# The alignment's choices moved from VectorE to TensorE and ScalarE, in a perceiver, state-space and expert kernel

## What was changed

The minima of a chunk are kept. TensorE forms, with unit matrices and their negatives, the differences "up less minimum" and "left less diagonal" in PSUM; ScalarE takes their signs; TensorE adds the signs with weights 1 and 1/4; ScalarE takes the sign of that sum; TensorE adds column number, tie and move into the values whose running maximum VectorE takes from PSUM; TensorE subtracts neighbours and ScalarE writes the steps. The last columns go to the next block of partitions by a TensorE product with a shifted unit matrix and a ScalarE operation, two rows at a time. Eight weight pieces run beside the alignment in one PSUM bank, one per two chunks; nine run beside the walk back. Their loads and stores are issued by SyncE, and the second product of a piece takes rounded operands.

```diff
# VectorE
-                    def choices(c):
-                        q = do(v.tensor_tensor(qk[:, :, :], up, left, ALU.is_gt))
-                        r = do(v.tensor_tensor(rk[:, :, :], up, diag, ALU.is_ge))
-                        a = do(v.tensor_tensor(ak[:, :, :], diag, left, ALU.is_le))
...
-                            for g in range(BLOCKS - 1):
-                                row = do(v.tensor_copy(R[32 * g + 32:32 * g + 64, (c + 1) * CHUNK + 1:(c + 2) * CHUNK + 1, 0:1],
-                                                       R[32 * g:32 * g + 32, c * CHUNK + 1:(c + 1) * CHUNK + 1, BI:BI + 1]))
-                        moves = choices(c)
+                    def largest(c):
+                        v.wait_ge(b_enter, c + 1)
+                        if c >= 2:
+                            v.wait_ge(b_dn, c - 1)
+                        v.tensor_tensor_scan(Nk[:, c % 2].rearrange("p c i -> p (c i)"), mk[:, :, :].rearrange("p c i -> p (c i)"),
+                                             p_enter[c % 2][:, 0:CHUNK * (BI + 1)], 0.0, ALU.mult, ALU.max).then_inc(b_max, 1)
...
                         for u in range(CHUNK):
                             s = c * CHUNK + u
+                            if s:
+                                v.wait_ge(b_row, s)
+                            if c and u % 2 == 0:
+                                v.wait_ge(b_edge, 2 * (c - 1) + u // 2 + 1)
+                            v.tensor_tensor(m1[:, c % 2, u, :], R[:, s, 0:BI], R[:, s, 1:BI + 1], ALU.min).then_inc(b_min, 1)
+                            v.wait_ge(b_min, s + 1)
+                            v.tensor_tensor_scan(R[:, s + 1, 1:BI + 1], m1[:, c % 2, u, :], Dk[:, s, :], R[:, s + 1, 0:1],
+                                                 ALU.min, ALU.add).then_inc(b_row, 1)
+                            if u == 1 and c >= 3:
+                                largest(c - 3)
# ScalarE
+                    for c in range(CHUNKS + 4):
+                        if c < CHUNKS - 1:
+                            edge(c, 0)
+                        if 2 <= c < CHUNKS + 2:
+                            move(c - 2)
+                        if c < CHUNKS - 1:
+                            edge(c, 1)
+                        if 1 <= c < CHUNKS + 1:
+                            sign(c - 1)
+                        if c >= 4:
+                            steps_out(c - 4)
+                        if c % 2 == 0 and c // 2 < EARLY:
+                            upper_piece(c // 2)
+                        if c % 2 == 1 and c // 2 < EARLY:
+                            lower_piece(c // 2)
+                    for i in range(EARLY, PIECES + 1):
                         if i < PIECES:
+                            upper_piece(i)
+                        if i > EARLY:
                             lower_piece(i - 1)
# TensorE
+                    def shift(c, h):
+                        s = c * CHUNK + 2 * h
+                        pe.wait_ge(b_row, s + 2)
+                        wait(pe, b_edge, 2 * c + h)
+                        pe.matmul(p_edge[:, 2 * h:2 * h + 2], lhsT=down32[:, :],
+                                  rhs=R[:, s + 1:s + 3, BI:BI + 1].rearrange("p c o -> p (c o)"),
+                                  start=True, stop=True).then_inc(b_shift, 1)
+
+                    def up_less_low(c):
+                        if c >= 2:
+                            pe.wait_ge(b_sign, c - 1)
+                        to = p_diff[c % 2][:, 0:CHUNK * BI].rearrange("p (c i) -> p c i", i=BI)
+                        pe.matmul(to, lhsT=ident[:, :], rhs=R[:, c * CHUNK + 1:c * CHUNK + 1 + CHUNK, 0:BI], start=True, stop=False)
+                        pe.matmul(to, lhsT=nident[:, :], rhs=m1[:, c % 2], start=False, stop=True)
...
+                    for c in range(CHUNKS + 4):
+                        if c < CHUNKS - 1:
+                            shift(c, 0)
+                        if 2 <= c < CHUNKS + 2:
+                            rank(c - 2)
+                        if 1 <= c < CHUNKS + 1:
+                            if c == CHUNKS:
+                                pe.wait_ge(b_row, CHUNKS * CHUNK)
+                            up_less_low(c - 1)
+                        if c < CHUNKS - 1:
+                            shift(c, 1)
+                        if 2 <= c < CHUNKS + 2:
+                            enter(c - 2)
+                        if 1 <= c < CHUNKS + 1:
+                            left_less_diag(c - 1)
+                        if 2 <= c < CHUNKS + 2:
+                            carry(c - 2)
+                        if c >= 4:
+                            differences(c - 4)
+                        if c % 2 == 0 and c // 2 < EARLY:
+                            piece_diff(c // 2)
+                    for i in range(EARLY, PIECES):
+                        piece_diff(i)
```

## The computation

```python
def _dtw_cost(D):                       # D: 64 x 256 distances of one of 32 batches
    row0 = jnp.cumsum(D[0])
    def row_step(prev_row, d_row):
        first = d_row[0] + prev_row[0]
        def col_step(left, inp):
            d_ij, up, diag = inp
            r = d_ij + jnp.minimum(jnp.minimum(up, left), diag)
            return (r, r)
        ...
def _backtrack(R, T1, T2):              # from the last cell back to the first
    def step(carry, _):
        ...
        choice = jnp.argmin(jnp.stack([cd, cu, cl]))
        ni = jnp.where(choice <= 1, i - 1, i)
        nj = jnp.where((choice == 0) | (choice == 2), j - 1, j)
        ...
x = x + _L0_xattn_ref(ctx_1024, _layernorm(x, axis=-1))
x = x + _L0_attn_ref(_layernorm(x, axis=-1), L0_attn_W_in, ...)
x = x + _L0_ffn_ref(_layernorm(x, axis=-1), L0_ffn_gate_W, ...)
```

## The kernel as it stood

| | |
|---|---|
| time, median of 3 runs | 910.07 us (906.29 to 910.88) |
| profiled execution | 906.74 us, span 905.0 us |
| PE / PEld busy | 739.8 us (82%) / 579.5 us (64%) |
| DVE busy | 653.4 us (72%) |
| ACT / POOL busy | 367.1 us (41%) / 464.3 us (51%) |
| mean granted TensorE clock | 0.881 of full |

### One profiled run, no edit

The page is one execution under the profiler, slowest core; times in us unless marked ns, Lnnn a source line. Parts: engine busy times, 40 slices in busy tenths (PEclk is TensorE's granted clock), DMA queues, the critical chain, the costliest instruction groups (busy, mean ns, idle before and its releaser), DMA issues.

```text
span 905.0 us, 15542 instructions
## 1 busy us (share of the span) xinstructions
PE 739.8 (82%) x5454; PEld 579.5 (64%) x5454; DVE 653.4 (72%) x1528; ACT 367.1 (41%) x672; POOL 464.3 (51%) x381
## 2 busy tenths in 40 slices
PE   4997633003785599999999999999999978898998
PEld 3773211002475477888888888888888757777877
DVE  5554999998594399998888888888888562525242
ACT  3663312000442344455454454545544334435342
POOL 4000000000020169999999999999999543334353
PEclk9998866556775699999999999999999977979799
DMA  6658923000930011111111111111111302022130
GB/s 188 194 159 186 267 61 110 12 9 3 288 105 1 12 48 37 47 48 37 47 48 37 47 45 40 47 37 48 48 36 37 106 2 93 31 88 72 46 118 24
DMA packets 76269, 65.74 MB, mean 73 GB/s; under 512 B 22906, under 2 KB 61827, under 8 KB 76195
## 3 DMA queue, kind: packets, MB, share of 16 engines
q1 hardware_dynamic: 65170, 56.23, 21.2%
q10 hardware_dynamic: 11024, 8.55, 3.1%
HBM read 55.07 MB, written 8.45 MB: 70 GB/s over the span
## 4 chain that ended last, share of the span: by engine, by line
PE 49%; DVE 10%; POOL 7%; issue 5%; ACT 3%; DMA 0%; POOLq 0%; DVEq 0%; SPq 0%; ACTq 0%
PE bank L1025 11%; PE bank L877 8%; PE bank L879 8%; PE bank L878 8%; PE bank L1012 4%; PE bank L989 3%; PE bank L1001 2%; POOL d_hh_low L1376 2%; POOL d_yg L1341 1%; PE bank L1093 1%; PE bank L1097 1%; POOL d_M L1332 1%; DVE d_acc L1545 1%; POOL d_steps L1320 1%; DVE bn L1389 1%
## 5 line engine op out<-in xcount | busy, mean ns | idle before, releaser
L1545 DVE SCALAR_TENSOR_TENSOR d_acc<-bank,cw,d_acc 128x504 f32<-128x504 f32 (+2 forms) x192 | 140.9, 734 | 51.5 <-ACT d_acc L1203 46.5
L1320 POOL TENSOR_TENSOR d_steps<-d_da_s,tri 128x1024 fp32r<-128x1024 f32 x64 | 123.2, 1926 | 39.4 <-DVE d_da_s L1469 39.4
L1332 POOL TENSOR_TENSOR d_M<-d_decay,d_G 128x512 f32<-128x512 f32 x64 | 105.4, 1647 | 50.3 <-ACT d_decay L1216 47.5
L1025 PE MATMUL bank<-w_out,d_yg 128*128 128x256 f32 x512 | 127.6, 392 | 1.0 <-POOL d_yg L1341 1.0
L877 PE MATMUL bank<-d_XT,w_in 128*128 128x512 f32 x264 | 118.0, 447 | 4.0 <-DVE d_acc L1545 4.0
L1376 POOL TENSOR_TENSOR d_hh_low<-d_hg,d_hh_up 128x256 fp32r<-128x256 f32 x72 | 58.5, 834 | 106.3 <-ACT d_hh_up L1299 99.3
L1311 POOL MEMSET d_gate<- 128x4 f32 x2 | 0.1, 112 | 211.8 <-POOLq L299 211.8
L878 PE MATMUL bank<-d_XT_low,w_in 128*128 128x512 f32 x264 | 105.6, 400 | 0.0
L1025 PEld LDWEIGHTS bank<-w_out,d_yg 128*128 128x128 f32 x512 | 92.0, 189 | 15.8 <-POOL d_yg L1341 1.7
L879 PE MATMUL bank<-d_XT,d_w_tile 128*128 128x512 f32 x256 | 101.3, 396 | 0.0
L1203 ACT ACTIVATE d_acc<-bank,cb,cw 128x512 f32<-128x512 f32 x64 | 49.9, 780 | 114.5 <-PE bank L879 114.5
(11 more groups left out here) (246 smaller groups left out, 1710.9 us busy)
## 6 DMA issues: line engine op xcount, KB each, us to landing
cr<-in_ctx_dram SPq DMA_DIRECT2D x32, 512.0 KB, 4.8
d_w_tile<-w_low SPq DMA_DIRECT2D x64, 256.0 KB, 2.6
d_gates<-gate_rows SPq DMA_DIRECT2D x32, 256.0 KB, 4.9
cr<-in_L_attn_W_in_dram ACTq DMA_DIRECT2D x16, 256.0 KB, 5.3
w_low<-cr ACTq DMA_DIRECT2D x16, 256.0 KB, 4.7
X<-in_x_dram SPq DMA_DIRECT2D x4, 512.0 KB, 6.4
distances<-a_ds SPq DMA_DIRECT2D x16, 128.0 KB, 3.4
Dk<-distances SPq DMA_DIRECT2D x16, 128.0 KB, 4.7
```

The costliest lines, as they stand in the source:

```text
L1025: mm = pe.matmul((p_o0, p_o1)[t // 2][:, D * (t % 2):D * (t % 2) + D], lhsT=yg[:, k % 2, P * t:P * t + P], rhs=w_out[:, c, :], start=(c == ...
L1320: pool.tensor_tensor(steps[:, k % 2], da_s[:, g, :, 2 * c:2 * c + 2].rearrange("p q (h o) -> p q h o", o=1).broadcast_to([P, 2 * GT, 2, T] ...
L1332: pool.tensor_tensor(M[:, k % 2], decay[:, k % 2], G[:, g].rearrange("p q (o t) -> p q o t", o=1).broadcast_to([P, GT, 2, T]), ALU.mult).t ...
L1545: ins = v.scalar_tensor_tensor(a, p_x[:, :].rearrange(AL, t=T)[:, :, 0:T - back], cw[:, c, i:i + 1], a, ALU.mult, ALU.add)
```

## On the chip

Slower: a run takes 5.8% more time than it did.

| | before | after |
|---|---|---|
| time, median | 908.18 us (4 runs, 901.54 to 910.88) | 961.01 us (4 runs, 957.02 to 961.79) |
| ratio | | 1.0584, interval 1.0516 to 1.0652 |
| profiled execution, span | 906.74 us, 905.0 us | 960.36 us, 958.6 us |

A forecast was written before the change was run, and what follows sets the result against it. TensorE was to replace VectorE as the limit of a chunk, at 4.1 us for 5.36: 24 us saved over 19 chunks, about 2 us lost at the last chunk, 1 us allowed at the start; net 23 us less, 887 us (874 to 903).

The forecast's parts named there:

- The path over TensorE and ScalarE to the next chunk's first column has two rows of slack and shows only when it queues behind a weight piece.: Alignment, from a pair's second row to the next chunk's first column: two rows of slack, no separate time charged.
- TensorE becomes the limit of a chunk, 4.1 us.: Alignment chunks: TensorE's 4.0 us exceeds VectorE's 3.2 us; 4.1 us taken per chunk, against 5.36 us before.
- 0.45 us for an f32 product of 256 columns: TensorE's work in an alignment chunk: four such products at 0.45 us each, 1.8 us of the 4.0 us.
- the 24 us expected: Alignment: saving over 19 chunks, 19 x (5.36 - 4.1) = 24 us.
- The last chunk's longer chain costs about 2 us: End of the alignment: the chain over three engines costs about 2 us more than the VectorE instructions it replaces.
- An earlier arrival of the first distances gives back 1 us.: Kernel start: first distances no longer share the transfers' start with the weight pieces; 1 us allowed.
- Nine pieces beside the walk back cost nothing.: Walk back: nine weight pieces at about 3 us each, 27 us, fit beside its 32 us at no cost.
- The strongest way to the other side: TensorE at half clock, 933 us.: Alignment: semaphore waits halve TensorE's clock, 4.0 us becomes some 6.5 us, kernel about 933 us; slower given 0.07.

## Looking back

### Why the prediction was wrong

**The main cause.** The kernel was forecast to be 23 us faster and became 53 us slower. In the changed kernel the block edges run through ScalarE, whose queue also holds the weight pieces. Before the copy of each lower piece from the third on, ScalarE waited for a store which SyncE issued behind look-ups that ScalarE had released one instruction earlier: 38.3 us in six waits within the alignment, five of 5.3 us and a first one of 11.7 us, which a slow load on SyncE had lengthened. The edges stood behind them, TensorE's products behind the edges, VectorE's rows behind the products, and the alignment went from 98.4 to 145.9 us. With four buffers for the lower pieces in place of two, and nothing else changed, the kernel took 915.12 us and not 961.01: 46 of the 53 us. With the store issued ahead of the look-ups, and two buffers, it took 931.66 us. The same kind of wait stood on ScalarE before the change, here between 84 and 181 us (total, times, longest):

```profile
ACT cr L639 <- DMA w_low<-cr: 14.2, 8, 5.6
```

It cost nothing there, since nothing of VectorE's chain hung on ScalarE: VectorE worked 94.1 of 99 us between 82 and 181 us.

By the Trainium skill, "PSUM — Partial Sum Buffer", section "Engine vs sequencer instructions", the queue of ScalarE is strictly first in, first out, and TensorE's products start and complete in program order. This trace agrees: TensorE's shift had ended at 118.8 us, yet the edge made from it began at 130.17, only after the copy at 129.68, before which ScalarE had idled 11.67 us.

**"The path over TensorE and ScalarE to the next chunk's first column has two rows of slack and shows only when it queues behind a weight piece."** This is the step that failed. It named the place and put its price at nothing. The slack was counted against the duration of the instructions ahead in the queue, not against the transfers on which they wait. Two rows are 1.3 us and an edge takes 0.26 us; the piece ahead of it waited 5.3 to 11.7 us.

**"TensorE becomes the limit of a chunk, 4.1 us."** Wrong, though the sum of its work was about right: 4.0 us had been forecast, and with four lower buffers and three of minima TensorE was busy for 7.35 us of the 9.22 us of two chunks (148.16 to 157.38), 3.7 us for each. One term of it was luck. The 0.45 us for an f32 product of 256 columns was the mean duration of one record, of which such a product has two that overlap; from one such product to the next it came to 0.43 us at full clock (136.54 to 136.97).

But the sum of an engine's work did not set the chunk. With no piece beside the alignment a chunk took 4.69 us at full clock, with VectorE working 3.0 us of it (idle 1.69 us at each start) and TensorE 72% busy. Neither engine was full. VectorE's first row waited for a product that TensorE does only behind the shift of the last row of the chunk before, so the two took turns. With pieces and four lower buffers the mean was 4.99 us (12 chunks, from a first row at 118.92 to one at 178.80 us), against 5.36 before. So of the 24 us expected only (5.36 - 4.99) x 19 = 7 us existed. A third buffer of minima, added to the four, took the wait for the product away and brought one for TensorE's differences and one for the edge: a chunk of 4.6 us and an alignment 5.1 us shorter, but 913.39 against 915.12 us, which is within the noise. Which single hand-over is worth the most stays open: putting the carry ahead of the product gave 910.72 us and a chunk no shorter, because the running maximum then waited for the differences.

**"The last chunk's longer chain costs about 2 us."** Mis-sized: 5.5 us. From the last row to the first look-up went 8.7 us before and 14.2 us after, with two waits of the running maximum (2.45 and 1.46 us) and 2.8 us for the last table transfer, which had been hidden before.

**"An earlier arrival of the first distances gives back 1 us."** Right by itself, 1.8 us, but ScalarE stood 7.1 us before the first raw piece, now issued behind the distances, and the third chunk's start waited 11.8 us. With no piece beside the alignment the same start waited 3.4 us. In the kernel with four lower buffers the wait is still there, 11.9 us. It costs more than the 7 us that the chunks gave: the alignment with four buffers took 100.8 us against 98.4 before. That kernel's span is 9.7 us above the one of before, and the parts close: the start 1.5 us earlier, the alignment 2.4 longer, the tail 5.5 longer, the walk back equal, the layers behind it 3.3 longer, and why was not followed.

**"Nine pieces beside the walk back cost nothing."** Right: the walk back took 32.6 us against 32.5.

**"The strongest way to the other side: TensorE at half clock, 933 us."** The right direction by a wrong cause, and the rival's time was 28 us too low. The clock did fall, to 0.67 and 0.70 of full in the stretches with stalls, and a 256-column f32 product went from 0.60 to 1.06 us after the 10.6 us pause. But TensorE had idled behind ScalarE before it fell. With four lower buffers it was 1.00 from 120 to 182 us without anything done for it. What the clock cost by itself was not separated; it lies within the 46 us that the buffers gave back.

### What to carry to other kernels

Before a step is moved onto an engine, list what else stands in that engine's instruction order and which transfers those instructions wait for; an engine off the path may wait without cost, and the same wait is paid for once a link of the critical chain stands behind it. Where one queue issues both look-ups and stores, a wait can close into a ring (A releases B's first transfer, A's next instruction waits for B's second one): order the issues by when they are waited for (29 us here), or use more buffers (46 us here with four in place of two; three were not tried). Where engines wait for one another in a loop, as VectorE and TensorE do here, its length is the sum of the steps around it, and the busiest engine's work is only its lower bound.

### What the runs showed that I had not expected

- A wait that the profile names need not be the cause: taking the 90.3 us wait for the product away changed the kernel by nothing (960.45 against 961.01 us); 60.6 and 29.6 us of other waits stood at once in its place.
- A stall costs more than itself: behind the 10.6 us pause the next products ran at about half their speed (1.06 us in place of 0.60), and from the shift to the next row went 3.0 us (130.57 to 133.55), where it took 1.6 us one chunk later (137.41 to 139.00). The rows do not say how much of the 1.4 us is the clock.
- The load of one 32-element row broadcast to 128 partitions held SyncE's queue for 16.95 us (15.40 us before), and every look-up and store behind it. The load of a second row of the same shape, right behind it, held the queue for 0.43 us, so the shape alone does not explain the 16.95 us; the cause stays open. Before, nothing urgent stood there.
- The kernel with all weight pieces behind the alignment tied with the kernel before, 905.93 us in its one run against 906.73 us, though its walk back ended 5.7 us earlier (216.47 against 222.17): 4.9 us were lost again in the later layers, and why was not followed.
